# Stencil and adapter kernel, prologue: the centre and column coefficient grids completed by accumulating transfers instead of VectorE additions

**Trace summary.** The page is one execution under the profiler, slowest core; times in us unless marked ns, Lnnn a source line. Parts: engine busy times, 40 slices in busy tenths (PEclk is TensorE's granted clock), DMA queues, the critical chain, the costliest instruction groups (busy, mean ns, idle before and its releaser), DMA issues.

```text
span 646.9 us, 12899 instructions
## 1 busy us (share of the span) xinstructions
PE 611.6 (95%) x3907; PEld 463.8 (72%) x3907; DVE 602.8 (93%) x909; ACT 542.3 (84%) x991; POOL 559.0 (86%) x490
## 2 busy tenths in 40 slices
PE   2894999999999999999999999999999999999994
PEld 0454777777878777777787777777787877777782
DVE  4899799999999999999999999999999999999965
ACT  0365799989999888999989988899999999988874
POOL 3056899999999999999999999999999999999951
PEclk9996999999999999999999999999999999999998
DMA  7866556666667766666667776666666776666452
GB/s 270 328 261 198 121 138 189 189 178 166 194 195 211 211 175 181 189 177 174 184 188 207 211 201 164 193 188 175 166 195 195 211 211 176 181 191 174 91 180 97
DMA packets 32735, 121.65 MB, mean 188 GB/s; under 512 B 3647, under 2 KB 4214, under 8 KB 27982
## 3 DMA queue, kind: packets, MB, share of 16 engines
q1 hardware_dynamic: 22656, 87.80, 36.1%
q0 software_dynamic: 9264, 33.05, 29.5%
q10 hardware_dynamic: 798, 0.59, 0.3%
HBM read 50.09 MB, written 38.31 MB: 137 GB/s over the span
## 4 chain that ended last, share of the span: by engine, by line
POOL 61%; issue 20%; PE 9%; DVE 4%; DMA 2%; ACT 2%; POOLq 1%; ACTq 0%; DVEq 0%
POOL Yp L347 20%; POOL C L340 12%; POOL D L321 9%; POOL D L323 8%; POOL U L330 5%; PE x_ps L622 4%; POOL var_eps L352 3%; POOL rstd L354 3%; DMA U<-in_L_cond_up_W_dram 2%; PE x_ps L666 2%; PE y_ps L656 1%; POOL Ym L337 1%; POOL Z L316 1%; DVE c_ym L795 1%; ACT u L402 1%
## 5 line engine op out<-in xcount | busy, mean ns | idle before, releaser
L340 POOL TENSOR_TENSOR C<-f,W 128x1024 f32<-128x1024 f32 x63 | 159.3, 2529 | 4.4 <-ACT W L430 0.3
L347 POOL TENSOR_TENSOR Yp<-u,c_yp 128x1020 f32<-128x1020 f32 (+1 forms) x63 | 149.7, 2377 | 0.0
L656 PE MATMUL y_ps<-comb,hT 128*128 128x512 f32 x256 | 131.0, 593 | 0.8 <-ACT hT L518 0.8
L666 PE MATMUL x_ps<-xT,downT 128*128 128x512 f32 x256 | 115.2, 593 | 0.7 <-ACT xT L496 0.7
L658 PEld LDWEIGHTS y_ps<-wide,xbT 128*128 128x128 f32 x512 | 64.0, 140 | 67.5 <-issue 67.5
L420 ACT ACTIVATE u_ps<-f,dt_u 128x1024 f32<-128x1024 f32 x64 | 71.4, 1116 | 47.3 <-DVE V L883 43.9
L907 DVE SCALAR_TENSOR_TENSOR y_ps<-y_ps,neg_mean,gamma 128x512 f32<-128x512 f32 x128 | 90.2, 751 | 4.6 <-ACT spent L479 4.6
L922 DVE SCALAR_TENSOR_TENSOR g<-y_ps,rstd,beta 128x512 f32<-128x512 f32 x128 | 89.7, 743 | 1.9 <-POOL rstd L354 1.6
L858 DVE TENSOR_TENSOR Z<-u_ps,c_z 128x1024 f32<-128x1024 f32 x63 | 77.1, 1224 | 10.6 <-ACT u_ps L420 6.9
L479 ACT ACTIVATE spent<-y_ps,neg_mean 128x512 f32<-128x512 f32 x128 | 87.0, 693 | 0.0
L883 DVE TENSOR_TENSOR V<-u_ps,D 128x1024 f32<-128x1024 f32 x63 | 77.2, 1225 | 8.4
(11 more groups left out here) (145 smaller groups left out, 1240.4 us busy)
## 6 DMA issues: line engine op xcount, KB each, us to landing
f<-in_x_dram SPq DMA_DIRECT2D x32, 1024.0 KB, 4.9
out_dram<-g SPq DMA_DIRECT2D x64, 512.0 KB, 3.1
U<-D POOLq DMA_DIRECT2D x63, 512.0 KB, 5.1
comb<-comb_dram SPq DMA_DIRECT2D x32, 258.0 KB, 4.3
comb_dram<-staged SPq DMA_DIRECT2D x1, 1032.0 KB, 4.3
c_c<-in_L_cond_B_grid_dram SPq DMA_DIRECT2D x1, 1024.0 KB, 7.1
c_xm<-in_L_cond_A_grid_dram SPq DMA_DIRECT2D x1, 1024.0 KB, 9.5
c_z<-in_L_cond_B_grid_dram SPq DMA_DIRECT2D x1, 1024.0 KB, 16.8
```

The costliest lines, as they stand in the source:

```text
L340: pool.tensor_tensor(out=C[:, h, :, :], in0=f[:, k, :, J], in1=W[:, :, :], op=ALU.mult).then_inc(s["c_done"], 1)
L347: pool.tensor_tensor(out=Yp[:, h, :, 0:n], in0=u[:, k, :, lo:lo + n], in1=c_yp[:, :, lo:lo + n], op=ALU.mult).then_inc(s["y_done"], 1)
L656: pe.matmul(y_ps[t][:, :], hT[:, t * P:t * P + P], comb[:, k, 0:DD], start=True, stop=False, skip_group_check=True)
L666: last = pe.matmul(x_ps[(CB + k) % 2][:, :], downT[:, c, :], xT[:, c, :], start=(c == 0), stop=(c == CB - 1))
```

**Timings so far.**

| what | before |
|---|---|
| time, median of 3 runs | 649.99 us (648.95 to 651.17) |
| the profiled execution's own time | 648.7 us |
| its span | 646.9 us |
| busy over the span: PE, DVE, ACT, POOL | 95%, 93%, 84%, 86% |
| mean busy share of the DMA engines, 10-15, 15-20, 20-25, 25-30 us | 1.02, 1.07, 1.01, 0.94 |
| the same, 30-35, 35-40, 40-45, 45-50 us | 0.03, 0.88, 0.91, 0.47 |
| c_z load: its issue in the sync queue | from 6.58 us, 9.51 us long |
| first comb store issued; first comb row's load issued | 33.99 us; 56.80 us |
| U for batch 0, first half: start on VectorE | 32.08 us |
| V for batch 0, second half: start, mean | 58.60 us, 1.23 us |
| granted TensorE clock, 50-60 us and 60-80 us | 0.74 and 0.88 |

**Computes.**

```
Af, Bf = A_grid[None] * f[:, None], B_grid[None] * f[:, None]      # A: 2 grids, B: 3 grids, 512 x 512
df = -(grad(Af[0], rows) + grad(Af[1], cols)) \
     + 0.5 * (grad2(Bf[0], rows) + grad2(Bf[1], cols) + mixed(Bf[2]))
x  = maximum(f + df * dt[b], 0)
h  = gelu(x @ down_W.T + down_b)                                   # 512 -> 128
h  = h @ expert_W[idx].T + expert_b[idx] + domain_emb[idx]         # 16 experts
y  = h @ up_W.T + up_b + x
out = layernorm(y) * ln_gamma + ln_beta
```

**Patch.** c_c and c_ym get B1 by two transfers from DRAM that add to what lies in the tile (`accum_op=ALU.add`), issued by GpSimd; c_yp is made in one instruction. B0 and A0 are loaded first, the expert weights are loaded in two parts by ScalarE's queue, the up weights in 2 KB pieces (the transposes undo the order), and the vectors are summed by GpSimd. Row selections, `downT` and the staging tiles move along. Blank lines are left out.

```diff
@@ -117,8 +117,8 @@
         expert = firstG.rearrange("p n j d -> p (n j d)").rearrange("p (e a) -> p e a", e=E)
         staged = sb("staged", [P, R, DD + CB])
         row3 = lambda v: v[:, 0:3 * (DD + CB)].rearrange("p (n q) -> p n q", n=3)
-        stages = [staged[:, :, :], row3(xbT[:, :, :].rearrange("p c s -> p (c s)")), row3(xT[:, :, :].rearrange("p c s -> p (c s)")),
-                  row3(u[:, 1, :, :].rearrange("p t d -> p (t d)")), row3(firstG.rearrange("p n j d -> p (n j d)")), comb[:, :, :]]
+        stages = [staged[:, :, :], row3(u[:, 1, :, :].rearrange("p t d -> p (t d)")), row3(xbT[:, :, :].rearrange("p c s -> p (c s)")),
+                  row3(B1s.rearrange("p t d -> p (t d)")), row3(firstG.rearrange("p n j d -> p (n j d)")), comb[:, :, :]]
         stage_rows = [range(0, 4), range(4, 7), range(7, 10), range(10, 13), range(13, 16), range(16, 18)]
         G = len(stages)
@@ -181,6 +182,9 @@
         @block.sync
         def _(sp):
+            sp.dma_start(c_c[:, :, :], grid_v[1][0]).then_inc(grid_in["B0"], 16)
+            sp.dma_start(c_xm[:, :, :], grid_v[0][0]).then_inc(grid_in["A0"], 16)
             for m in range(2):
                 for side in range(2):
                     r0 = 2 * m + (0, S - 4)[side]
@@ -188,14 +192,10 @@
                     sp.dma_start(rf[p0:p0 + NB, :, :], x[:, r0:r0 + 2, :]).then_inc(s["border_in"], 16)
             for side in range(2):
                 sp.dma_start(far_f[NB * side:NB * side + NB, :], x[:, (S - 1, 0)[side], :]).then_inc(s["border_in"], 16)
-            sp.dma_start(c_c[:, :, :], grid_v[1][0]).then_inc(grid_in["B0"], 16)
-            sp.dma_start(c_xm[:, :, :], grid_v[0][0]).then_inc(grid_in["A0"], 16)
             sp.dma_start(f[:, 0, :, :], x_v[0]).then_inc(f_in[0], 16)
-            sp.dma_start(expert, expert_W.rearrange("e p a -> p e a")).then_inc(s["expert_in"], 16)
-            sp.dma_start(c_z[:, :, :], grid_v[1][2]).then_inc(grid_in["B2"], 16)
             sp.dma_start(B1s, grid_v[1][1]).then_inc(grid_in["B1"], 16)
             sp.dma_start(c_ym[:, :, :], grid_v[0][1]).then_inc(grid_in["A1"], 16)
+            sp.dma_start(c_z[:, :, :], grid_v[1][2]).then_inc(grid_in["B2"], 16)
             sp.dma_start(f[:, 1, :, :], x_v[1]).then_inc(f_in[1], 16)
             def comb_store(n):
@@ -204,7 +204,10 @@
                 sp.wait_ge(s["comb_sb_ready"], rows_n[-1] + 1)
                 sp.dma_start(comb_dram[rows_n[0]:rows_n[-1] + 1].rearrange("e p d -> p e d"), stages[n]).then_inc(comb_stored[n], 16)
-            for n in range(G):
+            sp.wait_ge(s["cym_in"], 16)
+            sp.wait_ge(s["cc_in"], 16)
+            for n in (1, 0, *range(2, G)):
                 comb_store(n)
             sp.dma_start(gamma[:, :], ln_gamma.partition_broadcast(P)).then_inc(s["small_in"], 16)
             sp.dma_start(beta[:, :], ln_beta.partition_broadcast(P)).then_inc(s["small_in"], 16)
@@ -272,6 +275,8 @@
             for q in range(4):
                 pool.dma_start(dt2[NB * q:NB * q + NB, :], dt_b.rearrange("(b a) -> b a", a=1)).then_inc(s["dt2_in"], 16)
             pool.dma_start(idx_i[:, :], expert_id.rearrange("(a b) -> a b", a=1)).then_inc(s["ids_in"], 16)
+            pool.wait_ge(s["vecs_in"], 96)
+            pool.tensor_tensor(out=vec_a, in0=vec_a, in1=vec_b, op=ALU.add).then_inc(s["vec_sum"], 1)
             for side in range(2):
                 for j in range(4):
                     r, e = (j, j) if side == 0 else (3 - j, 3 - j)
@@ -279,6 +284,13 @@
                     pool.memset(w_edge[:, 0, side, :, j:j + 1], GRAD2[r])
                     pool.memset(w_edge[:, 1, side, :, j:j + 1], sign * GRAD[r])
                     pool.memset(w_edge[:, 2, side, :, j:j + 1], sign * EDGE[e] if e < 3 else 0.0).then_inc(s["pads_zeroed"], 1)
+            pool.wait_ge(s["coef_ready"], 3)
+            pool.dma_start(c_c[:, :, :].rearrange("p t d -> p (t d)"), grid_v[1][1].rearrange("p t d -> p (t d)"), accum_op=ALU.add).then_inc(s["cc_in"], 16)
+            pool.wait_ge(s["coef_ready"], 5)
+            pool.wait_ge(s["yghost_ready"], 2)
+            pool.dma_start(c_ym[:, :, :].rearrange("p t d -> p (t d)"), grid_v[1][1].rearrange("p t d -> p (t d)"), accum_op=ALU.add).then_inc(s["cym_in"], 16)
             def first_products():
@@ -332,7 +344,7 @@
                 if h:
                     if not known(b):
-                        pool.wait_ge(s["coef_ready"], 9)
+                        pool.wait_ge(s["cym_in"], 16)
                     pool.tensor_tensor(out=Ym[:, h, :, 0:1], in0=u[:, k, :, H - 1:H], in1=c_ym[:, :, H - 1:H], op=ALU.mult).then_inc(s["ycol_done"], 1)
                     add_d()
@@ -369,7 +381,7 @@
                 for side in range(2):
                     r0, p0 = (0, S - 4)[side], 32 * n + 4 * side
                     act.dma_start(grid_rows[p0:p0 + 4, :], grid[r0:r0 + 4, :]).then_inc(s["rows_in"], 16)
-            act.dma_start(upN.rearrange("p (c a) -> p c a", c=CB), up_W.rearrange("(c p) a -> p c a", p=P)).then_inc(s["up_in"], 16)
+            act.dma_start(upN, up_W.rearrange("(p c) a -> p (c a)", c=CB)).then_inc(s["up_in"], 16)
             act.wait_ge(s["vecs_zeroed"], 2)
             act.dma_start(vec_a[0:E, :], expert_b).then_inc(s["vecs_in"], 16)
             act.dma_start(vec_b[0:E, :], domain_emb).then_inc(s["vecs_in"], 16)
@@ -377,7 +389,9 @@
             act.dma_start(vec_b[KEEPN:KEEPN + 1, :], domain_emb[E - 1:E, :]).then_inc(s["vecs_in"], 16)
             act.dma_start(vec_b[V_UPB:V_UPB + CB, :], up_b.rearrange("(c p) -> c p", p=P)).then_inc(s["vecs_in"], 16)
             act.dma_start(vec_b[V_DOWNB:V_DOWNB + 1, :], down_b.rearrange("(a p) -> a p", a=1)).then_inc(s["vecs_in"], 16)
+            act.dma_start(expert[:, 0:E // 2, :], expert_W[0:E // 2].rearrange("e p a -> p e a")).then_inc(expert_in[0], 16)
             act.dma_start(downN, down_W).then_inc(s["down_in"], 16)
+            act.dma_start(expert[:, E // 2:E, :], expert_W[E // 2:E].rearrange("e p a -> p e a")).then_inc(expert_in[1], 16)
             act.wait_ge(s["weights_t"], 1)
             act.activation(upT[:, :], x_ps[1][:, :], ACT.Copy).then_inc(s["weights_ready"], 1)
@@ -398,7 +412,7 @@
                     act.wait_ge(s["y_done"], (b - 1) * 2)
                 elif known(b):
-                    act.wait_ge(comb_stored[3], 16)
+                    act.wait_ge(comb_stored[1], 16)
                 act.activation(u[:, k, :, :].rearrange("p t d -> p (t d)"), f[:, k, :, :].rearrange("p t d -> p (t d)"),
                                ACT.Copy, scale=column(dt_u, b)).then_inc(s["u_ready"], 1)
@@ -426,16 +440,17 @@
                     act.wait_ge(s["c_done"], b * 2 + h)
                 if isinstance(b, int) and b == 0:
-                    act.wait_ge(s["coef_ready"], 5 + 3 * h)
+                    act.wait_ge(s["cc_in"], 16)
                 act.activation(W[:, :, :], c_c[:, :, H * h:H * h + H], ACT.Identity, bias=one[:, :],
                                scale=column(dt_w[h], b)).then_inc(s["w_ready"], 1)
             def comb_rows(n):
                 rows_n = stage_rows[n]
                 first = rows_n[0]
-                if n == 2:
-                    act.wait_ge(s["ghosts_ready"], 1)
+                if n == 3:
+                    act.wait_ge(s["coef_ready"], 5)
+                    act.wait_ge(s["yghost_ready"], 1)
                 if n == 4:
                     act.wait_ge(s["comb_ps_ready"], E)
@@ -446,10 +461,10 @@
                         act.wait_ge(s["comb_ps_ready"], e + 1)
                     act.activation(stages[n][:, e - first, 0:DD], y_ps[e % R][:, :] if e < E else upT[:, :], ACT.Copy).then_inc(s["comb_sb_ready"], 1)
+            scale_half(0, 0, 0)
+            scale_by_dt(0, 0)
             act.wait_ge(s["weights_t"], 2)
             act.activation(downT[:, :, :].rearrange("p c a -> p (c a)"), x_ps[0][:, :], ACT.Copy).then_inc(s["weights_ready"], 1)
-            scale_half(0, 0, 0)
-            scale_by_dt(0, 0)
             act.wait_ge(s["bias_ready"], CB)
             comb_rows(0)
             act.wait_ge(grid_in["B2"], 16)
@@ -492,7 +507,7 @@
                     if isinstance(b, int) and b == 0 and c == 0:
-                        act.wait_ge(comb_stored[2], 16)
+                        act.wait_ge(s["ghosts_ready"], 1)
                     act.activation(xT[:, c, :], x_ps[(c + k) % 2][:, :], ACT.Relu).then_inc(s["x_taken"], 1)
                     if c == 1:
                         if not last:
@@ -536,15 +551,11 @@
             last.then_inc(s["co_ps"], 1)
             pe.wait_ge(s["up_in"], 16)
             for c in range(CB):
-                last = pe.transpose(x_ps[1][:, c * P:c * P + P], upN[:, c * P:c * P + P], ident)
+                last = pe.transpose(x_ps[1][:, :].rearrange("a (p c) -> a c p", c=CB)[:, c, :], upN[:, c * P:c * P + P], ident)
             last.then_inc(s["weights_t"], 1)
-            for r in range(2):
```

(71 more changed lines are left out.)

**Effect.** New time over old: 1.0173, so slower.

The changed kernel takes 661.54 us (median; 660.41 to 662.12) against 650.22 us before, measured beside it: a ratio of 1.0173 with a 95% interval of 1.015 to 1.0197. So it is 11.3 us slower. The profiled execution took 662.12 us with a span of 660.3 us (before 648.7 and 646.9).

A forecast was written before the change was run, and what follows sets the result against it. The prediction took the first 60 us, from 32 us a chain of waits almost wholly through VectorE, as what the change shortens: 13 + 1 - 5 = 9 us saved, giving 641 us, range 636 to 648.

The forecast's parts named there:

- 13 us saved on VectorE: Start, 32 to 60 us: dropping four B1 sums and making c_yp in one piece earlier saves 13 us at most.
- 1 us for an earlier start: Up weights in larger pieces come sooner; only 1 us counted, as the expert load may hold ScalarE.
- 5 us lost to the two accumulating transfers: Accumulations and the comb stores waiting for them end about 4 to 6 us late; 5 us taken off.
- the step that priced the move of the expert load: Expert load in ScalarE's queue may hold ScalarE as it held the sync queue for 9.5 us; gain counted 1 us.
- The 14.19 us that the forecast quoted for the up weights: Wait for the up weights in the chain ahead of the VectorE rows; larger pieces should bring them sooner.
- about 12 us of full engines: Two 1 MB accumulations, at 5.8 us per MB of all 16 engines, which are full from 10 to 30 us.
- the way that the forecast named, Ym and the comb rows: Accumulations' cost arrives because Ym waits for c_ym and the first comb row comes hardly earlier; 5 us.
- The forecast's way to the other side, 655 us: Accumulations run at a third of the rate under the loads, comb stores start near 45 us instead of 34.
- the rows added up to 12.4 us: VectorE chain rows: c_yp, both c_ym sums and a blocked tiny instruction; 2.63, 3.19, 2.35, 1.21, 1.81, 1.22 us.
- otherwise waits: c_yp is made in one piece earlier, in time when VectorE has nothing else to do; part of the 13 us.
- the loop kept its pace: The change acts in the first 60 us; behind them the loop is unchanged, so only its earlier start saves.

The follow-up runs named there:

- the cut-down run: Changed kernel with the expert load back in the sync queue behind the first image and both accumulations cut to 16 columns of one row per partition: 644.66 us, ratio 0.9926.

**Why the prediction was wrong.**

The forecast was 641 us (636 to 648) with a chance of 0.86 for faster; the kernel took 661.5 us against 650.2. Its sum was 13 us saved on VectorE, 1 us for an earlier start, and 5 us lost to the two accumulating transfers.

**The main cause: the step that priced the move of the expert load.** The forecast said that the load might hold ScalarE in issuing, as it had held the sync engine for 9.5 us, and allowed for that by counting only 1 us of gain for the start. Issuing was not the cost: ScalarE was free again at 14.9 us. The cost lay in the transfer engines. They serve the queues of the sync engine and of ScalarE packet for packet (264 and 264 packets, that is pieces of a transfer, from 15 to 20 us); one of the first carries 7.2 KB, one of the second 512 bytes. So down_W, 256 KB behind half of the expert load, took 31.7 us to land. TensorE takes its prologue work in order, and the expert matmuls started at 45.2 us instead of 28.2. With the expert load alone moved back to the sync queue, the changed kernel took 650.7 us instead of 661.5, with both accumulations in place. With down_W put ahead of the expert load in ScalarE's queue it took 656.0 us, and then TensorE waited for the expert weights until 39.3 us.

Placing the expert load in ScalarE's queue and changing nothing else made the kernel before 2.9 us slower (649.6 to 652.4 us). It did so by the same equal turns, but not through down_W, for which TensorE waited only 0.3 us: without the small expert pieces the sync queue carried large pieces only, and the up weights, small pieces in ScalarE's queue, let TensorE start 3.1 us later (21.3 us instead of 18.2).

The equal packet counts could have been read ahead: the kernel before loads its up weights in the same small pieces in the same queue, and has 262 and 267 packets from 10 to 15 us. The 14.19 us that the forecast quoted for the up weights had this effect in it. The change shortened it there, to 10.2 us with pieces of 2 KB, and made it anew with a load of four times the bytes, half of it ahead of down_W.

**What the accumulating transfers cost was mis-sized.** The forecast took two of them to cost about 12 us of full engines and charged 5 us. The first figure was near: one piece of 8 KB took 0.63 us of an engine where a plain one took 0.32 us, and 128 such pieces over 16 engines make an estimated 5.0 us for one transfer of 1 MB, 10 us for both. What reached the end was more than 5 us: cutting both to a sliver gained 6.1 us with the expert load in the sync queue and 9.0 us with it in ScalarE's queue. Nor did it come by the way that the forecast named, Ym and the comb rows. In the first pair the accumulations kept the load of the A1 grid back, so that VectorE made c_yp at 31.5 us instead of 26.3. In the second they slowed the turns of the queues, so that down_W landed 9.4 us sooner without them and the expert matmuls started at 35.8 us instead of 45.2.

The forecast's way to the other side, 655 us, had the accumulations delay the comb stores. The stores did start at 55 us, but because the expert matmuls were late: both accumulations had landed by 39 us. Such a delay was seen only in the run with the expert load in the sync queue and c_yp behind the border terms, where the stores waited 4.4 us for the accumulation into c_ym.

**The saving of 13 us on VectorE was too large by half or more.** With neither the misplaced load nor the accumulations' work, the kernel took 644.7 us against 649.9 before, a gain of 5.2 us. Two reasons are seen. First, the rows added up to 12.4 us as long as the same work stood beside GpSimd's: the half of c_c took 2.63 us beside a GpSimd product and 1.21 us without one, the half of c_ym 3.19 and 1.22 us, and the tiny sum for the ghosts 2.35 us where the two products of the same size took 0.18. At the shorter lengths the six rows make an estimated 6.3 us. In the cut-down run such holds fell on the index arithmetic instead, three instructions on 32 numbers lasting 1.85, 2.29 and 2.27 us. Second, the change puts c_yp ahead of the border terms on VectorE, where it waits for the A1 grid. The forecast took that for a time in which VectorE "otherwise waits". That was so in the changed kernel, where down_W was later still; with the expert load in the sync queue, and A1 behind it, moving c_yp behind the border terms gained 2.9 us (650.7 to 647.8). That these two account for all of the missing gain is not shown.

**What held:** the loop kept its pace, and the whole loss was there by batch 2. Some VectorE work did leave the path: between the first expert matmul and V of the second half, the changed kernel made up 6.2 us of its 17.0. Of these, 3.0 us were lost again before batch 2, where TensorE waited for the first accumulation of D into U; it took 7.5 us to land instead of 5.5.

**What to carry to other kernels.**

Before moving a load to another queue, count packets in both queues over a stretch where the engines are full. If the counts are equal, as they were here, a queue with small pieces gets bytes in proportion to its piece size, and whatever stands behind them is held back until the large queue runs dry. Here it paid to keep the small-piece load in the queue of the large ones (10.8 us) and, with that load left in the other queue, to put what the first matmuls need ahead of it (5.5 us); larger pieces were tried on the up weights alone. A load that leaves a queue changes the turns of the others too, as the late up weights showed. And before summing VectorE rows as a saving, look for the same shape elsewhere in the timeline: what it takes with GpSimd idle is its own length, and the rest may move to whatever stands there next.

**What the runs showed of the hardware.**

In the same 5 us of the changed kernel, a packet of 8 KB of an accumulating transfer from DRAM took 0.63 us of one transfer engine and a plain one of 8 KB 0.32 us, while three queues moved 81, 81 and 82 packets.

VectorE instructions with both inputs in SBUF, and one with a single input on 32 integers, lasted until GpSimd's running product ended (1.85 to 2.29 us instead of 0.16 to 0.18), while the 1024-column products that read one input from PSUM kept their 1.2 us beside GpSimd. It went the other way as well: in the kernel before, where VectorE had begun c_yp and the sum into c_ym ahead of them, two of GpSimd's products took 3.28 and 3.35 us; in the changed kernel, without these, the same two took 2.36 us each. The Trainium skill's "SBUF — State Buffer", in the section SBUF: two separate sides, tells of an exclusive lock on a port pair that VectorE and GpSimd share, for VectorE instructions with two SBUF inputs or in a two-port mode. The lengths of the two-input instructions agree; whether the one with a single input ran in such a mode, no run shows.
